# The end of a streamed matrix product: four ring tiles without their W, conversions one by one

**Profiler page.** How to read it: one execution, slowest core, us unless ns; L and a number is a source line. 1 busy time by engine, 2 the same in 40 slices (tenths; PEclk the granted TensorE clock), 3 DMA queues, 4 the chain that set the end, 5 groups by cost and what they waited for, 6 DMA issues and landing times.

```text
span 144.7 us, 2776 instructions
## 1 busy us (share of the span) xinstructions
PE 103.8 (72%) x785; PEld 98.2 (68%) x785; DVE 94.5 (65%) x222; ACT 96.2 (66%) x63; POOL 3.7 (3%) x15
## 2 busy tenths in 40 slices
PE   0310599959679595959779595958869996999980
PEld 0310598849588584849678484859768885988970
DVE  0302978858484957758484956848489795878693
ACT  3203648768484958758484957848489796889971
POOL 1000000000000000000000000000000000000071
PEclk9999999999999999999999999999999999999996
DMA  6989999998989898999999999999999999999913
GB/s 183 413 367 458 443 413 466 390 474 382 482 375 489 375 482 382 474 398 459 405 451 413 443 428 428 436 420 466 390 418 433 438 423 405 423 405 404 384 45 118
DMA packets 4853, 58.16 MB, mean 402 GB/s; under 512 B 542, under 2 KB 1310, under 8 KB 2546
## 3 DMA queue, kind: packets, MB, share of 16 engines
q1 hardware_dynamic: 4706, 57.93, 95.0%
q10 hardware_dynamic: 144, 0.20, 0.4%
HBM read 57.60 MB, written 0.52 MB: 402 GB/s over the span
## 4 chain that ended last, share of the span: by engine, by line
DMA 63%; PE 14%; ACT 8%; DVE 6%; issue 5%; DVEq 1%; SPq 1%; ACTq 0%; POOLq 0%
DMA xw<-loop 54%; PE acc L415 14%; DMA w_last<-ends 8%; ACT x_ring L234 8%; DVE y_sum L347 2%; DVE dve_out L314 1%; DVE parts L307 1%; DVE parts L309 1%; DVE parts_last L307 1%; DVE row_sum L356 0%; DVE row_sum L371 0%; DVEq L307 0%; SPq L202 0%; DVEq L327 0%; ACTq L234 0%
## 5 line engine op out<-in xcount | busy, mean ns | idle before, releaser
L415 PE MATMUL acc<-parts,x_ring 128*128 128x258 f32 (+1 forms) x744 | 98.8, 290 | 36.7 <-ACT x_ring L234 22.7
L415 PEld LDWEIGHTS acc<-parts,x_ring 128*128 128x128 f32 (+1 forms) x744 | 93.3, 193 | 42.0 <-issue 27.5
L234 ACT ACTIVATE x_ring<-xw 128x2048 fp32r (+1 forms) x45 | 84.9, 1912 | 40.7 <-POOLq L192 28.6
L314 DVE SCALAR_TENSOR_TENSOR dve_out<-xw 128x1024 bf16 x46 | 56.1, 1219 | 0.0
L307 DVE CAST parts<-xw 128x256 fp32r x46 | 13.5, 294 | 29.3 <-POOLq L192 21.2
L309 DVE TENSOR_TENSOR parts<-xw,parts 128x256 fp32r<-128x256 f32 x46 | 19.6, 426 | 4.8
L197 POOL TENSOR_SCALAR y<-y_sum,row_sum 128x128 f32<-128x128 f32 x5 | 3.2, 645 | 137.3 <-DVE row_sum L356 137.2
L307 DVE CAST parts_last<-w_last 128x640 fp32r<-128x640 f32 x1 | 0.8, 820 | 7.7 <-DMA w_last<-ends 7.7
L255 ACT ACTIVATE x_last<-x_final 128x640 fp32r<-128x640 f32 (+2 forms) x10 | 5.6, 623 | 0.2
L415 PE MATMUL acc<-parts_last,x_last 128*128 128x258 f32 x40 | 5.0, 282 | 0.0
L415 PEld LDWEIGHTS acc<-parts_last,x_last 128*128 128x128 f32 x40 | 4.9, 189 | 0.0
(11 more groups left out here) (21 smaller groups left out, 4.6 us busy)
## 6 DMA issues: line engine op xcount, KB each, us to landing
xw<-loop SPq DMA_DIRECT2D x12, 3456.0 KB, 26.2
xw<-loop SPq DMA_DIRECT2D x3, 2304.0 KB, 25.9
xw<-loop SPq DMA_DIRECT2D x3, 1152.0 KB, 26.1
x_final<-ends SPq DMA_DIRECT2D x5, 320.0 KB, 23.1
xw<-loop SPq DMA_DIRECT2D x2, 576.0 KB, 24.5
x_final<-ends SPq DMA_DIRECT2D x1, 640.0 KB, 26.2
xw_short<-ends SPq DMA_DIRECT2D x1, 378.0 KB
w_last<-ends SPq DMA_DIRECT2D x1, 320.0 KB, 12.0
```

Of the source, the lines that this page charges most:

```text
L234: nc.scalar.activation(x_ring[:, slot(s):slot(s) + UNIT, :], xw[:, bass.ds(DEEP * i % RING + slot(s), UNIT), 0:B], ACT.Copy).then_inc(x_re ...
L314: return nc.vector.scalar_tensor_tensor(tiles(dve_out[0:rows, buf, 0:n * f // 2], n), low(words[:, :, 0:f // 2]), 0.0, low(words[:, :, f / ...
L415: return nc.tensor.matmul(acc[:, b, 0:N], x, parts, start=first, stop=last)
```

**Starting point.**

| what | value |
|---|---|
| time, median of 3 | 146.54 us (146.53 to 146.59) |
| the profiled execution's own time | 146.53 us |
| its span | 144.7 us |
| busy: TensorE, ScalarE, VectorE | 103.8, 96.2, 94.5 us |
| transfers | 58.16 MB, mean 402 GB/s |
| last VectorE work for the output (L392) | 142.12 to 142.41 us |

**Reference program.**

```python
entities = jnp.einsum('be,le->bl', entity_idxs, W)
s = jnp.sum(entity_idxs, axis=1)
s_safe = jnp.where(s != 0, s, 1.0)
scale = jnp.where(s != 0, 1.0 / s_safe, 1.0)
return entities * scale[:, None]
```

**Change tried.**

- The ring's pieces end with 4, 4, 4, 2, 2; the last four ring tiles are transferred one by one as x alone, each 128 x 1024.
- The W of these four stands with that of the last five tiles in `w_last` (nine tiles), which is loaded behind the first piece. VectorE takes their parts from there.
- ScalarE converts the last eight ring tiles one by one (before: the last two).
- VectorE checks the last five tiles' bank 6 ahead of `finish(2)` (before: behind `finish(3)`).

```diff
--- before.py
+++ after.py
@@ -26,13 +26,15 @@
 RING = 24
 PIECE = 6
 MAIN = 3 * RING
-TAIL = (4, 4, 4, 2, 2, 2, 1, 1)
+TAIL = (4, 4, 4, 2, 2)
 PIECES = (PIECE,) * (MAIN // PIECE) + TAIL
 LOOP = MAIN + sum(TAIL)
-UNITS = LOOP // UNIT
+X_ONLY = DEEP
+UNITS = (LOOP + X_ONLY) // UNIT
 W_LAST_BEHIND = 0
 
 LAST = 5
+W_LAST = X_ONLY + LAST
 FINAL = ((0, 2, 0, LAST),) + tuple((b, b + 1, 0, LAST) for b in range(2, 7)) + ((7, 8, 0, 3), (7, 8, 3, LAST))
 
 CHECKED = tuple((k, k + 1) for k in range(6)) + ((6, 8),)
...
@@ -64,7 +66,7 @@
     B, L = out.shape
     BANKS = B // P
     ROW = B + L
-    short = E - (LOOP + LAST) * P
+    short = E - (LOOP + W_LAST) * P
     table = edges(short, B, L)
     PART = L + 1
     N = 2 * PART
@@ -83,6 +85,8 @@
         at = FIRST_TILE[k] * P * ROW
         return loop[at:at + PIECES[k] * P * ROW].rearrange("(p j f) -> p j f", p=P, j=PIECES[k])
 
+    x_only = loop[LOOP * P * ROW:LOOP * P * ROW + X_ONLY * P * B].rearrange("(k p f) -> k p f", k=X_ONLY, p=P)
+
     with ExitStack() as ctx:
         def sb(name, shape, dt):
             return ctx.enter_context(nc.sbuf_tensor(name, shape, dt))
@@ -92,7 +96,7 @@
 
         xw = sb("xw", [P, RING, ROW], F32)
         xw_short = sb("xw_short", [P, 1, ROW], F32)
-        w_last = sb("w_last", [P, LAST, L], F32)
+        w_last = sb("w_last", [P, W_LAST, L], F32)
         x_final = sb("x_final", [P, BANKS, LAST, P], F32)
         x_ring = sb("x_ring", [P, DEEP, B], F32R)
         parts = sb("parts", [P, DEEP, N], F32R)
@@ -117,13 +121,13 @@
 
 
 
-        WHOLE = LOOP + LAST
+        WHOLE = LOOP + W_LAST
         room = xw.rearrange("p r f -> p (r f)")
         w_full = tiles(room[:, 0:(WHOLE + 1) * (L + 1)], WHOLE + 1)
         x_full = room[:, (WHOLE + 1) * (L + 1):(WHOLE + 1) * (L + 1) + B]
 
         short_in = sem("short_in")
-        piece_in = [sem(f"piece_in_{k}") for k in range(len(PIECES))]
+        piece_in = [sem(f"piece_in_{k}") for k in range(len(PIECES) + X_ONLY)]
         tiles_in = sem("tiles_in")
         w_last_in = sem("w_last_in")
         final_in = [sem(f"final_in_{k}") for k in range(NF)]
@@ -187,7 +191,7 @@
             nc.gpsimd.memset(one[:, :], 1.0)
             nc.gpsimd.memset(low_max[:, :], 0.0).then_inc(ones_set, 1)
 
-            for k, n in enumerate(PIECES):
+            for k, n in enumerate(PIECES + (1,) * X_ONLY):
                 pool.wait_ge(piece_in[k], 16)
                 pool.sem_inc(tiles_in, n)
             for d, (b0, b1) in enumerate(DONE[:POOL_DONE]):
@@ -208,7 +212,12 @@
                 j = FIRST_TILE[k] % RING
                 sp.dma_start(xw[:, j:j + n, :], piece(k)).then_inc(piece_in[k], 16)
                 if k == W_LAST_BEHIND:
-                    sp.dma_start(w_last[:, :, :], tiles(edge(1), LAST)).then_inc(w_last_in, 16)
+                    sp.dma_start(w_last[:, :, :], tiles(edge(1), W_LAST)).then_inc(w_last_in, 16)
+            for k in range(X_ONLY):
+                old = LOOP + k - RING
+                sp.wait_ge(dve_checked, used(old // UNIT))
+                sp.wait_ge(x_ready, in_ring(old))
+                sp.dma_start(xw[:, (LOOP + k) % RING, 0:B], x_only[k]).then_inc(piece_in[len(PIECES) + k], 16)
             for k, (b0, b1, j0, j1) in enumerate(FINAL):
                 sp.dma_start(x_final[:, b0:b1, j0:j1, :],
                              edge(2 + k).rearrange("p (b j f) -> p b j f", b=b1 - b0, f=P)).then_inc(final_in[k], 16)
@@ -235,20 +244,13 @@
                                      xw[:, bass.ds(DEEP * i % RING + slot(s), UNIT), 0:B],
                                      ACT.Copy).then_inc(x_ready, UNIT)
 
-            def unit_singly(i, s):
-                u = SLOTS * i + s
-                act.wait_ge(products_done, used(u - SLOTS))
-                for j in range(UNIT):
-                    act.wait_ge(tiles_in, UNIT * u + j + 1)
-                    at = (UNIT * u + j) % RING
-                    nc.scalar.activation(x_ring[:, slot(s) + j:slot(s) + j + 1, :], xw[:, at:at + 1, 0:B],
-                                         ACT.Copy).then_inc(x_ready, 1)
-
-            with act.Fori(0, UNITS // SLOTS - 1) as i:
+            with act.Fori(0, LOOP // DEEP - 1) as i:
                 for s in range(SLOTS):
                     unit(i, s)
-            unit(UNITS // SLOTS - 1, 0)
-            unit_singly(UNITS // SLOTS - 1, 1)
+            for t in range(LOOP - DEEP, LOOP + X_ONLY):
+                act.wait_ge(tiles_in, t + 1)
+                act.wait_ge(products_done, used((t - DEEP) // UNIT))
+                nc.scalar.activation(x_ring[:, t % DEEP, :], xw[:, t % RING, 0:B], ACT.Copy).then_inc(x_ready, 1)
 
             for k, b, j0, j1 in CONVERTED:
                 act.wait_ge(final_in[k], 16)
...
@@ -322,9 +327,9 @@
             low_sum(xw_short[0:short, :, 0:B], 0, 1, rows=short).then_inc(dve_checked, 2)
 
             dve.wait_ge(w_last_in, 16)
-            split(w_last[:, :, :], parts_last[:, :, :], 2).then_inc(parts_last_ready, 1)
-
-            with dve.Fori(0, UNITS // SLOTS) as i:
+            split(w_last[:, X_ONLY:, :], parts_last[:, :, :], 2).then_inc(parts_last_ready, 1)
+
+            with dve.Fori(0, LOOP // DEEP) as i:
                 for s in range(SLOTS):
                     u = SLOTS * i + s
                     at = DEEP * i % RING + slot(s)
@@ -335,6 +340,16 @@
                     dve.wait_ge(dve_checked, used(u - 2))
                     low_sum(xw[:, bass.ds(at, UNIT), 0:B], u + 1, s).then_inc(dve_checked, 1)
 
+            for u in range(LOOP // UNIT, UNITS):
+                dve.wait_ge(products_done, used(u - SLOTS))
+                at = UNIT * u - LOOP
+                split(w_last[:, at:at + UNIT, :], parts[:, slot(u):slot(u) + UNIT, :],
+                      u + 3).then_inc(parts_ready, UNIT)
+                dve.wait_ge(tiles_in, UNIT * u + UNIT)
+                dve.wait_ge(dve_checked, used(u - 2))
+                at = UNIT * u % RING
+                low_sum(xw[:, at:at + UNIT, 0:B], u + 1, u % 2).then_inc(dve_checked, 1)
+
             def check(c):
                 for k in range(*CHECKED[c]):
                     dve.wait_ge(final_in[k], 16)
@@ -382,9 +397,9 @@
             check(4)
             add_pair(1)
             invert(1)
+            check(5)
             finish(2)
             finish(3)
-            check(5)
             finish(4)
             finish(5)
             dve.wait_ge(inverse_done, len(DONE))
@@ -424,7 +439,7 @@
             pe.wait_ge(parts_ready, 1)
             multiply(x_ring[0:short, SHORT_SLOT, :], parts[0:short, SHORT_SLOT, :],
                      first=True).then_inc(products_done, 2)
-            with pe.Fori(0, LOOP // DEEP) as i:
+            with pe.Fori(0, UNITS // SLOTS) as i:
                 for s in range(SLOTS):
                     for j in range(UNIT):
                         t = DEEP * i + slot(s) + j
@@ -491,9 +506,11 @@
     for n in PIECES:
         loop.append(np.concatenate([x_tiles[at:at + n], w_tiles[at:at + n]], axis=2).transpose(1, 0, 2))
         at += n
+    loop += [x_tiles[t] for t in range(LOOP, LOOP + X_ONLY)]
     ends = [np.concatenate([x_t[:short], w_t[:short]], axis=1), side_by_side(w_tiles[LOOP:])]
     for b0, b1, j0, j1 in FINAL:
-        x_end = x_tiles[LOOP + j0:LOOP + j1, :, b0 * P:b1 * P].reshape(j1 - j0, P, b1 - b0, P)
+        first = LOOP + X_ONLY
+        x_end = x_tiles[first + j0:first + j1, :, b0 * P:b1 * P].reshape(j1 - j0, P, b1 - b0, P)
         ends.append(x_end.transpose(1, 2, 0, 3).reshape(P, -1))
     nc = bacc.Bacc("TRN2", target_bir_lowering=False, num_devices=1)
     arrays = {"loop": np.concatenate([part.reshape(-1) for part in loop]),
```

More of the change, by code:

```diff
@@ L52, in edges @@
 def edges(short, B, L):
-    shapes = [(short, B + L), (P, LAST * L)]
+    shapes = [(short, B + L), (P, W_LAST * L)]
     shapes += [(P, (b1 - b0) * (j1 - j0) * P) for b0, b1, j0, j1 in FINAL]
@@ L277, in _ @@
                 load_w(WHOLE, 1, tiles(edge(0)[:, B:], 1), rows=short)
-                load_w(LOOP, LAST, tiles(edge(1), LAST))
+                load_w(LOOP, W_LAST, tiles(edge(1), W_LAST))
                 for k, n in enumerate(PIECES):
@@ L295, in _ @@
                     t += count * n
+                with act.Fori(0, X_ONLY) as k:
+                    load_x(k + t, x_only.rearrange("k p (b f) -> k p b f", f=P)[k])
+                t += X_ONLY
                 with act.Fori(0, LAST) as j:
```

**Outcome.** Run time stayed within half a per cent, down by 0.25%.

The kernel after took 146.05 us, median of 10 (145.79 to 146.63), against 146.53 us for the kernel before in the same comparison (146.29 to 146.69): ratio 0.9975, 95% interval 0.9965 to 0.9985. It is faster by about 0.4 us; I had forecast no change. The profiled execution of after (146.63 us) is the longest of its ten, so its absolute times are late; its distances are not.

A forecast was written before the change was run, and what follows sets the result against it. Transfers were taken to set the ring up to 120.40 us, TensorE after that; +0.64 us of later landing less 0.60 us of idles gave +0.04 us for the first two banks, hence 146.55 us, range 146.15 to 146.85.

The forecast's parts named there:

- later landing: Ring's last piece of four tiles: 262 KB of W queued ahead at 412 GB/s lands it 0.64 us later.
- I count both idles as gone: 0.60 us.: TensorE's idles of 0.33 and 0.27 us, from converting pairs whole, vanish with one-by-one conversion: -0.60 us.
- VectorE's earlier share: VectorE has W parts ready before x lands; claimed to be off the path.
- The check of bank 6 was worth 0: VectorE's tail behind the first bank sum: the check stands inside that stretch before and after, so moving it is worth 0.
- The other side: Tail slack absorbs half the later landing while both idles go: -0.3 us, 146.2 us; faster by over 0.2% given 0.29.

**Why the prediction was wrong.**

The prediction was a sum of two terms: a later landing of the ring's last piece of four tiles (+0.64 us, as the W of four ring tiles moves ahead of it in the queue; called the early W below) against idle time of TensorE that converting tiles one by one removes (-0.60 us). It came to no change, 146.55 us. Both mechanisms are there. The restarts were worth far more than forecast, and the loads landed a little earlier than forecast.

**Main cause.** The kernel is faster because TensorE, which sets the time from the landing of that piece on, no longer stops and restarts twice in the last twelve ring tiles. From its start on that piece to the first two finished banks it took 14.01 us before and takes 12.93 us after. With the transfers of the change in place, the check of bank 6 where it was before and the tiles converted in pairs, the kernel took 146.94 us; with the last eight tiles one by one and nothing else different, 145.95 us.

**The step that failed: "I count both idles as gone: 0.60 us."** They are gone, but 0.60 us is not what they cost; the two stops cost 1.08 us. The 0.60 us was read from the idle times ahead of TensorE's stretches, 0.33 and 0.27 us. The whole cost is seen from start to start: 32 matmuls took 4.39 and 4.33 us in the kernel before, as TensorE finished a pair, ScalarE converted a whole pair (1.93 us) and TensorE went on; 32 in a stream take 3.82 us. That is 0.57 and 0.51 us. Converted one by one, the first tile is there after 0.97 us, and TensorE has it before it runs out of work.

The idle rows miss a part of this. The prediction took the 4.06 us of a short stretch for the price of four tiles, but a stretch costs more than its matmuls: 32 take 4.06 us, 96 take 11.70 us, hence 0.119 us for each and 0.24 us for each start. The end of a stretch accounts for 0.16 us of that, as the last matmul is shown as 0.28 us long where the next would have started after 0.12 us; the rest is the slower beginning, with 0.19 us from the first matmul's start to the second's. The profile models the ends of matmuls, so the line between idle and busy is less sure than their sum. Two restarts are 0.60 + 2 x 0.24 = 1.08 us, which is what the stretch lost.

Put to the test with exactly one restart (the first pair of the last eight tiles converted whole), the forecast of 13.45 us for the stretch was met (13.45), where idle time alone would give 13.25, and the kernel took 146.40 us. TensorE's granted clock was 1.00 in all these stretches. By the Trainium skill's page "TensorE: Matmul & The Clock Gate", section "Step-by-step: what each phase is for", the drain of one matmul overlaps the fill of the next in a stream, while an isolated one can't hide its drain; the trace agrees, with 0.28 us for a matmul (its end is modelled) against 0.12 us between starts.

**The later landing, +0.64 us, was near for the bytes and too large for the kernel.** The first piece of the ring lands ahead of the moved W, the last piece of four behind it. Between the two landings stand 107.61 to 107.63 us in the three traces without the early W and 108.19 to 108.23 us in the five with it. So the 262 KB cost about 0.6 us. But the first piece landed earlier, at 12.54 to 12.66 us in four of the five and at 12.78 and 12.80 us in two of the three, and this the forecast didn't have. In those four the last piece of four landed at 120.73 to 120.85 us, 0.33 to 0.45 us after the 120.40 of before. The other two traces started late, one of each sort: the first piece landed at 13.25 us with the early W and at 13.11 us without, and the last piece of four at 121.48 and 120.72 us. Why the first piece lands earlier isn't explained by any run. Between medians, the early W with pairs converted whole cost 0.48 us (146.94 against 146.46 us).

**The transfers bring nothing alone.** With pairs converted whole, x alone and W early made the kernel slower, 146.94 against 146.46 us. What they do for one-by-one conversion is take away one last restart: without them TensorE waited 0.21 us for the W parts of the last pair, and its stretch to the first two banks was 13.50 us, 0.57 us longer than after. Against a landing 0.4 us later that is little gain, and none in the time: one-by-one conversion alone took 145.94 us, and with the transfers added, the check left in place, 145.95 us. The prediction called VectorE's earlier share (the W parts ready before x lands) off the path. That holds while pairs are converted whole; once TensorE runs without a stop, the last W parts are on it.

**The check of bank 6 was worth 0, as predicted.** Moved alone, it gave 146.54 us against 146.50 us, and VectorE works without a stop from the first bank sum to the last output, 5.35 to 5.37 us, wherever the check stands.

**The other side.** As the way to a faster kernel I had named a later landing absorbed by slack in the tail, 146.2 us. The time came out near that, but not by that way: no slack absorbed the landing, as TensorE started 2.34 us behind it in every trace. A third of the error lay in the landing (+0.40 instead of +0.64 us), two thirds in the restarts (1.08 instead of 0.60 us). Together +0.40 - 1.08 gives -0.68 us in the traces, and it was -0.5 us between medians (145.95 us with the check in its old place, against 146.46 us); the rest of the gap isn't explained. The whole change measured -0.4 us in one comparison with the kernel before (ratio 0.9975, 0.9965 to 0.9985) and nothing in another (1.0000, 0.9978 to 1.0022), since part of its executions take longer; the one of these that was profiled took 146.63 us, with the piece landing at 121.49 us.

**What to carry to other kernels.**

Price a restart of TensorE from start to start, not by idle time: take the time from one stretch's start to the next (here 4.39 and 4.33 us for 32 matmuls) and subtract what the same matmuls take in a long stretch (3.82 us). Or compare the busy time of a long and a short stretch, and add what a stretch costs beyond its matmuls (here 0.24 us) to each idle row (here 0.3 us). The idle row alone gave little more than half the price here. Where one change removes several waits, see which of them returns in another form when each part is done alone: here the early W paid for itself only by a wait that the one-by-one conversions had laid bare, and those conversions alone took the same time (145.94 against 145.95 us). Where a term is a shift of a landing, subtract the shift of the first load's landing from it: here one trace of before and one of after gave 1.09 us, of which 0.6 us belonged to the change.

**What the runs showed of the hardware that was not expected.**

- The sixteen parts of a load can keep a constant distance over a whole execution. In one execution of the kernel after the last part landed 1.22 us behind the first at the first piece and 1.26 us at the last piece of four; in another 0.51 and 0.54 us. The last part sets when work starts. The Trainium skill's page "DMA: Bandwidth & Descriptors", section "Why a DMA increments its semaphore by 16 and not by 1", says the same of what a wait sees: a transfer runs on up to 16 engines that finish independently, and only the full count means that all data landed.
- Executions much longer than the fastest of their kernel came with the early W only (the W of four ring tiles moved to the front of the queue). Of 53 executions of kernels with it, 10 were more than 0.8 us above their kernel's fastest in the same comparison (up to 1.9 us); of 79 without it, none was more than 0.7 us above. The profiled one of these (146.63 us) was late by the landing of its loads from the first one on: 13.3 us, where the execution of 145.97 us had 12.6 us. A late start isn't theirs alone: with one-by-one conversion and the old transfers, the profiled execution (146.35 us, 0.5 us above its kernel's fastest) had its first piece at 13.1 us. Why the longest executions came only with the early W, and whether the others were late for the same reason, stays open.
